# Identity products in TensorE's waits, and a later wait for memsets, in an eight-stage transformer kernel

## The diff under test

TensorE gets further products with the identity, in the norms, in differential attention, band attention, the shared expert, at the last pair of linear attention, in the expert FFN and in the first steps of the last stage. Their results go to PSUM banks that are written anew before they are read. In linear attention the wait for the memsets of `state` and `vals` moves from ahead of the first product to ahead of the first outer product. In one step of the last stage, `turn(n - 1, 1, 0)` is issued ahead of `turn_attention`.

```diff
--- before.py
+++ after.py
@@ -116,6 +116,11 @@
 def keep_busy(core, pe, columns, bank=0):
 
     pe.matmul(core.ps[:, bank, 0:columns], core.ident[:], core.xnT[:, 0:columns], start=True, stop=True)
+
+
+def keep_turning(core, pe, blocks, bank=0):
+
+    pe.matmul(core.ps[:, bank, 0:blocks * P].rearrange("p (b c) -> p b c", b=blocks), core.ident[:], core.ident[:].unsqueeze(1).broadcast_to([P, blocks, P]), start=True, stop=True)
 
 
 def row_statistics(core, dve, src, tiles, done):
@@ -206,6 +211,10 @@
         for t in range(TILES):
             pe.wait_ge(sems.xn_ready, c0 * TILES + t + 1)
             pe.transpose(core.ps[:, 4 + t // 2, (t % 2) * P:(t % 2 + 1) * P], core.xn[:, t], core.ident[:]).then_inc(sems.turned, 1)
+            if t == 1 and result is not None:
+                keep_turning(core, pe, 1, result.spare)
+        if result is not None:
+            keep_turning(core, pe, 2, result.spare)
 
     @block.scalar
     def _(act):
@@ -432,8 +441,9 @@
                     input_here(core, pe, t // 2)
                 pe.matmul(ps[:, t, 0:3 * P], core.xnT[:, t * P:(t + 1) * P], w.wT[:, 0:3 * P], start=True, stop=True).then_inc(S.qkv_psum, 1)
             for t in range(TILES):
-                if t:
-                    keep_busy(core, pe, BANK, 4)
+                keep_busy(core, pe, BANK, 4)
+                if t == 0:
+                    keep_busy(core, pe, BANK // 2, 4)
                 pe.wait_ge(S.rotated, t + 1)
                 for c in range(2):
                     last = pe.transpose(ps[:, 6 + c, t * P:(t + 1) * P], rot[:, t, c * P:(c + 1) * P], core.ident[:])
@@ -450,14 +460,19 @@
                 if n + 1 < STEPS:
                     for u in range(2):
                         score(2 * n + 2 + u)
+                else:
+                    keep_busy(core, pe, BANK, 0)
                 values(n)
                 if n % len(ROUNDS) == 1 and n > len(ROUNDS):
                     turn_outputs(n // len(ROUNDS) - 1)
+            keep_busy(core, pe, BANK // 2 + P, 0)
             turn_outputs(PER - 1)
+            keep_busy(core, pe, BANK, 0)
             pe.wait_ge(S.weighed, PER)
             for t in range(TILES):
                 last = pe.transpose(ps[:, 0, t * P:(t + 1) * P], att[:, t].rearrange("p h d -> p (h d)"), core.ident[:])
             last.then_inc(S.att_turned, 1)
+            keep_busy(core, pe, BANK // 2, 1)
             pe.wait_ge(S.attT_ready, 1)
             for t in range(TILES):
                 pe.matmul(core.y_halves(t), attT[:, t * P:(t + 1) * P], w.wT[:, 3 * P:4 * P], start=True, stop=True).then_inc(S.y_psum, 1)
@@ -659,6 +674,9 @@
             for t in range(TILES):
                 if t + 1 < TILES:
                     score(t + 1)
+                if t == 0:
+                    keep_busy(core, pe, BANK, 7)
+                    keep_busy(core, pe, BANK // 2, 7)
                 pe.wait_ge(S.exp_ready, t + 1)
 
                 if t >= 2:
@@ -755,7 +774,7 @@
             pe.wait_ge(S.shifted, 1)
             keep_busy(core, pe, BANK, 7)
             pe.wait_ge(S.exp_ready, 1)
-            for _ in range(2):
+            for _ in range(4):
                 keep_busy(core, pe, BANK, 7)
 
         @block.scalar
@@ -909,6 +928,8 @@
                     return
                 pe.wait_ge(S.keys_ready, p + 1)
                 pe.wait_ge(S.v_ready, p + 1)
+                if p == 0:
+                    pe.wait_ge(S.zeroed, 1)
                 for t in range(TILES - 1):
                     last = pe.matmul(ps[:, TURN_BANK, t * 2 * VW:(t + 1) * 2 * VW], keys[:, t], vals[:, p % 2, t].rearrange("p h c -> p (h c)"),
                                      start=True, stop=True)
@@ -950,7 +971,6 @@
 
             pe.wait_ge(w.loaded, 16)
             input_here(core, pe, 1)
-            pe.wait_ge(S.zeroed, 1)
             for p in range(-1, PAIRS + 2):
                 project_turned(p + 1)
                 turn_keys(p)
@@ -959,6 +979,8 @@
                 outer_products(p)
                 project(p + 1, G_BANK, w.w_gate, S.gate_ready, S.g_psum)
                 project_out(p - 2)
+                if p == PAIRS - 1:
+                    keep_busy(core, pe, BANK, K_BANK)
                 outputs(p)
                 turn_outputs(p - 1)
 
@@ -1131,6 +1153,8 @@
                 last = pe.matmul(ps[:, ROUTE_BANK, t * E:(t + 1) * E], core.xnT[:, t * P:(t + 1) * P], w.router, start=True, stop=True)
             last.then_inc(S.routed, 1)
             for e in range(E):
+                if e == 1:
+                    keep_busy(core, pe, BANK, DOWN_BANK)
                 for c in range(CH):
                     gate_up(e, c)
                 if e:
@@ -1890,9 +1914,11 @@
                 turn_ffn(n - 3)
                 project(n - 1, 1, 1)
                 if n == 1:
-                    warm(5, 7)
+                    warm(7, 7)
                 turn(n - 1, 0, 0)
                 turn(n - 1, 0, 1)
+                if n == 1:
+                    keep_busy(core, pe, BANK // 2, 7)
                 gate_up(n - 3)
                 if n == 2:
                     warm(1, 7)
@@ -1905,18 +1931,24 @@
                     warm(1, 3)
                 down(n - 3)
                 weigh_values(n - 2, 0)
+                if n == 1:
+                    keep_busy(core, pe, BANK // 2, 7)
                 enter(n)
                 weigh_values(n - 2, 1)
                 if n < 2:
                     warm(1, 7)
+                    keep_busy(core, pe, BANK // 2, 7)
                 project(n, 0, 0)
                 project(n, 0, 1)
                 if n == STEPS + 1:
                     warm(1, 3)
+                if n == STEPS:
+                    turn(n - 1, 1, 0)
                 turn_attention(n - 2)
                 if n == 1:
                     warm(2, 7)
-                turn(n - 1, 1, 0)
+                if n != STEPS:
+                    turn(n - 1, 1, 0)
                 turn(n - 1, 1, 1)
                 if n == STEPS + 1:
                     keep_busy(core, pe, BANK // 4, 3)
```

## The computation

```python
x = L0_attn_x
x = x + _layernorm(_L0_attn_ref(_layernorm(x), Wq, Wk, Wv, Wproj, lambdas))  # differential attention, 16 heads
x = x + _layernorm(_L0_ffn_ref(_layernorm(x), w_gate, w_up, w_down))          # dequantized gated FFN
x = x + _layernorm(_L1_attn_ref(_layernorm(x), WQ, WK, WV))                  # band attention, one head
x = x + _layernorm(_L1_ffn_ref(_layernorm(x), W_shared, W_expert, W_gate, bias))  # shared expert
x = x + _layernorm(_L2_attn_ref(_layernorm(x), w_qkv, w_gate, w_out))        # linear attention, 16 heads of 64
x = x + _layernorm(_L2_ffn_ref(_layernorm(x), router, gating, up, down))     # 8 experts, top 2
x = x + _layernorm(_L3_attn_ref(_layernorm(x), w_qkv, w_out))                # causal attention, 16 heads of 8
x = x + _layernorm(_L3_ffn_ref(_layernorm(x), Wqkv, q_scale, k_scale, Wo, ln_g, ln_b, W1, b1, W2, b2))
# the last one is itself a transformer of 6 layers with attention in windows of 32
```

## The kernel as it stood

| | before |
|---|---|
| median of 3 runs | 745.36 us (738.58 to 749.68) |
| the profiled execution | 738.02 us |
| span on its slowest core (core 7) | 736.8 us |
| spans of the 8 cores | 725.6 to 736.8 us |
| PE busy | 653.2 us (89%) |
| DVE / ACT / POOL busy | 473.3 / 377.2 / 219.9 us |
| chain that ended last | PE 55%, issue 18%, ACT 13%, DVE 6%, POOL 4% |

### Profiler output for the unedited kernel

How to read it: one execution, slowest core, us unless ns; L and a number is a source line. 1 busy time by engine, 2 the same in 40 slices (tenths; PEclk the granted TensorE clock), 3 DMA queues, 4 the chain that set the end, 5 groups by cost and what they waited for, 6 DMA issues and landing times.

```text
span 736.8 us, 19596 instructions; the slowest of 8 cores (725.6 to 736.8 us)
## 1 busy us (share of the span) xinstructions
PE 653.2 (89%) x8160; PEld 430.2 (58%) x8160; DVE 473.3 (64%) x1043; ACT 377.2 (51%) x714; POOL 219.9 (30%) x208
## 2 busy tenths in 40 slices
PE   6878787999879989897879999999999999999895
PEld 4335343788746644454336666677666676666573
DVE  4465554655564574342567888788888887888833
ACT  4654344444342241334345666666666666666543
POOL 3101111000010050122446446445445445444400
PEclk9998998999999996698999999999999999999988
DMA  8970000000000000000001222322322322211100
GB/s 255 323 250 1 0 1 0 2 1 2 1 0 1 1 1 1 0 2 1 0 22 31 64 52 59 92 75 73 92 74 74 90 75 56 77 46 46 31 2 12
DMA packets 12760, 36.59 MB, mean 50 GB/s; under 512 B 2432, under 2 KB 2944, under 8 KB 12288
## 3 DMA queue, kind: packets, MB, share of 16 engines
q1 hardware_dynamic: 12672, 35.34, 16.6%
HBM read 26.48 MB, written 0.20 MB: 36 GB/s over the span
## 4 chain that ended last, share of the span: by engine, by line
PE 55%; issue 18%; ACT 13%; DVE 6%; POOL 4%; POOLq 1%; DVEq 1%; ACTq 0%
PE ps L1731 8%; PE ps L1831 5%; PE ps L1741 3%; PE ps L1783 3%; PE ps L1347 3%; PE ps L1819 2%; ACT L2033 2%; ACT lt_pr L1987 2%; PE ps L1366 2%; PE ps L882 2%; PE ps L927 2%; ACT L2021 2%; PE ps L1378 2%; ACT lt_gl L2026 1%; POOL x L190 1%
## 5 line engine op out<-in xcount | busy, mean ns | idle before, releaser
L1677 POOL TENSOR_TENSOR lt_qb<-lt_qa,lt_qb 128x1024 f32<-128x1024 f32 x36 | 85.1, 2363 | 138.0 <-DVE lt_qb L2076 138.0
L190 POOL TENSOR_SCALAR x<-x,shift 128x128 f32<-128x128 f32 x24 | 16.7, 709 | 227.3 <-DVE mv L127 227.3
L1682 POOL TENSOR_TENSOR lt_rot<-lt_qb,lt_rr 128x1024 f32<-128x1024 f32 x36 | 68.4, 1901 | 30.6 <-ACT lt_rr L315 28.5
L1731 PE MATMUL ps<-w_layer,lt_xT 128*128 128x512 f32 x144 | 73.2, 618 | 4.7 <-ACT lt_xT L1938 3.6
L2073 DVE TENSOR_TENSOR lt_qa<-ps,lt_rope 128x1024 f32<-128x1024 f32 x36 | 43.9, 1220 | 35.7 <-ACT lt_sq L1945 35.7
L118 PE MATMUL ps<-xnT,tables 128*128 128x512 f32 (+2 forms) x116 | 57.8, 620 | 6.3 <-DVE mv L127 6.3
L1945 ACT ACTIVATE lt_sq<-ps 128x1024 f32<-128x1024 f32 x36 | 36.9, 1025 | 48.7 <-PE ps L1731 48.7
L2076 DVE TENSOR_TENSOR lt_qb<-ps,lt_rope 128x512 f32<-128x512 f32 x72 | 46.0, 681 | 0.0
L1463 DVE TENSOR_REDUCE ca_top<-ps 128x2 f32<-128x1024 f32 (+3 forms) x32 | 25.3, 822 | 28.4 <-PE ps L1347 27.9
L2056 DVE TENSOR_REDUCE lt_ss<-lt_sq 128x16 f32<-128x1024 f32 x36 | 43.5, 1208 | 0.0
L1432 ACT ACTIVATE ca_probs<-ps 128x768 f32<-128x768 f32 (+1 forms) x24 | 20.8, 884 | 42.8 <-PE ps L1366 42.8
(11 more groups left out here) (288 smaller groups left out, 1464.6 us busy)
## 6 DMA issues: line engine op xcount, KB each, us to landing
w_layer<-in_layers SPq DMA_DIRECT2D x18, 512.0 KB, 4.1
lt_vals<-lt_vals SPq DMA_DIRECT2D x36, 128.0 KB, 2.4
lt_vals<-lt_vals SPq DMA_DIRECT2D x60, 64.0 KB, 2.3
w_layer<-in_layers SPq DMA_DIRECT2D x6, 576.0 KB, 5.0
w_sublayer<-in_weights SPq DMA_DIRECT2D x1, 3076.0 KB, 29.0
w_sublayer<-in_weights SPq DMA_DIRECT2D x1, 2560.0 KB, 20.3
w_layer<-in_layers SPq DMA_DIRECT2D x6, 384.0 KB, 3.3
tables<-in_tables SPq DMA_DIRECT2D x1, 1779.0 KB, 12.6
```

What stands on the lines that cost most here:

```text
L1677: pool.tensor_tensor(qb[:, c], qa[:, c], qb[:, c], ALU.add)
L1682: pool.tensor_tensor(rot[:, c].rearrange(heads, c=HD), qb[:, c].rearrange(heads, c=HD), rr[:, c].unsqueeze(2).broadcast_to([P, HEADS, HD]) ...
L1731: last = pe.matmul(ps[:, a, :], turned_input(n), weights(n).qkv[:, a * BANK:(a + 1) * BANK], start=True, stop=True)
```

## Forecast, written ahead of the run

TensorE bounds the touched stretches, by its clock when its products are on the path, or by idling and losing clock for what follows. Terms -7 - 1.5 + 1.5 - 1 = -8 us gave 735 us, range 724 to 744.

## Timing with the edit

Change in run time: -1.6%.

The changed kernel took 731.08 us (median of 4 runs, 729.65 to 731.53); the kernel before took 744.01 us in the same comparison (738.58 to 749.68). The ratio is 0.9842, with a 95% interval of 0.9805 to 0.988. The predicted 735 us (724 to 744) holds the measured time, and so does the outcome held most likely, a change within 2%.

A forecast was written before the change was run, and what follows sets the result against it.

The forecast's parts named there:

- The memset wait: First product of linear attention: moving the wait for the memsets takes away up to 1.9 us, counted as -1.5 us.
- The clock's price: Read between cores 3 and 7: 12.5 us of missing clock went with 11.2 us of time, about 0.9 us each.
- the amount: Touched stretches miss 12 us of clock in four places; two thirds return, 8 us of clock and 7 us of time.
- Causal attention: Not edited, about 12 us of missing clock; may fall either way when its start moves, counted as -1 us.
- the base: For the slowest core, -8 us set against the measured runs of the kernel before, giving 735 us.
- the half-clock stretch near 700 us: Last layer's tail, at granted clock 0.50: one of the places given identity products to win clock back.
- The fillers' own price: A filler of 512 columns takes 0.45 us at full clock; most lie in longer waits.
- The overrun of 1 to 2 us: Some fillers run over their waits and cost 1 to 2 us, counted as +1.5 us.

The follow-up runs named there:

- the early products alone: Kernel before with only the identity products of the norms, differential attention, band attention and shared expert added: ratio 0.9974, mean 741.8 us (9 runs).

## Looking back

### Why the prediction was right on the total, and where its steps missed

**The main cause is the clock of TensorE ahead of and into linear attention.** Before, TensorE idled in the waits of the norms, of differential attention, band attention and the shared expert, and then ran at half clock behind them. With identity products in those waits no core falls below full clock there, and linear attention's last K product comes 5.6 us sooner on the median core (178.2 for 183.8 us). The last stage is then entered 6.5 us sooner (346.7 for 353.2 us), and the kernel took 731.08 us for 744.01. With those products taken out of the changed kernel, the half-clock stretches near 54, 88 and 115 us were back, that product came 3.0 us later (181.2 us), and the kernel took 739.1 us (mean of 9 runs), where the kernel before took 742.8 us on that chip and the changed kernel 731 to 733 us on two others. Some 2 to 3 us of these 8 can be the chip's, since cores ran part of the expert FFN at 0.81 of full clock there. That a fall of the clock follows idle time and is undone by work is also what the Trainium skill says ("TensorE: Matmul & The Clock Gate", "What's actually happening": the default is throttled, and activity releases it). The traces agree: 0.50 behind the waits without the products, 1.00 with them. But idle time doesn't always cost the clock: a wait of 2.26 us at the start of the last stage stood on all eight cores of the kernel before, and six kept full clock through it.

**The memset wait: right in its idle time.** The prediction counted up to 1.9 us of idle time. With the wait put back alone, linear attention starts 1.4 us later, after 1.5 us of idle time for the memset, so the term (1.5 us) was of the right size. The clock came on top on one core of eight. The two runs with the wait put back took 734.91 and 737.26 us, more than this explains, and too few to say more, the more so as four cores lost 2.2 to 2.7 us to the 0.81 clock in the expert FFN.

**The clock's price was too high and the amount too small, and by luck the two nearly cancel.** The prediction took 0.9 us of time per microsecond of missing clock, from two cores of one execution, and expected 8 us of clock and 7 us of time back. In the two profiled executions the mean clock of the cores rose from 0.965 to 0.982, which is about 13 us of missing clock (half the time at half clock), and the mean core became 6.0 us shorter (732.8 to 726.8 us): about 0.5 for each. Means over more runs, on two chips (13 runs before, 4 after), say the same: 0.961 to 0.984, 0.023 x 735 = 17 us, for 9.0 us of time (734.8 to 725.8 us). Why it is less was only argued: in the norms TensorE's products are mostly fillers (the identity products), and half clock there costs nothing. Of the 13 us, 9.6 lie ahead of 130 us, where all the half-clock stretches came back and not two thirds, with one near 16 us that the sum had left out, and 3.2 in the last stage. Causal attention gave none: its mean clock was the same in both (0.855 and 0.853 over the cores from 270 to 345 us).

**The spread between cores and the base: not counted.** The slowest core sets the time, and the prediction summed what one core would gain. As means of the runs the time fell from 742.8 to 730.8 us, 12 us, but the mean core by 9 only. The slowest lay 6.7 us above the mean before and 3.8 us after. That this narrowing is the change's work isn't shown: in the 13 runs before, the distance goes from 4.2 to 10.5 us, it is largest where single cores ran at 0.942 to 0.952, and in the two profiled executions it is 4.0 and 3.3 us. The base of the forecast isn't plain either: 8 us less than the median of the runs (745.36 us) is 737, and 8 us less than the profiled execution (738.02 us) is 730.

**Causal attention: sign right, reason open.** The prediction gave it -1 us. From the start of the expert FFN's last gate and up product to the entry of the last stage the median core took 100.6 us before and 97.9 us after, but a second profile of the same changed kernel gave 100.1 us, with a mean clock of 0.821 from 270 to 345 us where the first has 0.853, and single cores of one execution take 92.6 to 99.5 us. The stage's own code is unchanged. So this term isn't shown to be other than chance. Here are two cores of one execution of the changed kernel (core 0, then core 5; the third number from the right is the granted clock):

```profile
270.00:300.00 30.00, 26.52 (x208) 13.17 (x207) 15.07 (x22) 9.65 (x12) 4.78 (x12) 0.94 0.00 1
```

```profile
270.00:300.00 30.00, 27.23 (x164) 13.03 (x168) 12.74 (x17) 7.82 (x9) 3.96 (x10) 0.72 0.00 1
```

The same program runs at 0.94 of full clock on one core and at 0.72 on the other. In this execution it is the largest part of what separates cores (92.6 to 99.5 us, where their spans are 722.6 to 730.1 us), and no experiment here isolated why a core falls on one side.

**The last stage: wrong on its gain, by a term that the prediction left out.** The prediction counted the half-clock stretch near 700 us among those that come back. It did in part: from the last entry of a tile to the end the mean core took 57.3 us for 58.5, and core 7 58.1 for 60.1. But the stretch from the third to the last entry, whose work is unchanged, became longer, 288.0 us for 285.7, by short pauses that move with the number of instructions ahead of them (the section on the hardware shows them). The added products moved them, and the prediction had no term for that. In total the last stage gained nothing: 380.7 us for 381.0. Its edits were still needed. With the last stage put back alone it took 384.6 us, mostly since a half-clock stretch then sits at its beginning on all eight cores (first step 19.6 us for 17.0), and the kernel took 737.0 us (mean of 8 runs). Its end took 57.1 us even so, so the shorter end isn't the work of these edits, and which edit's it is wasn't isolated. And with the early products alone, the 4.2 us won by the end of linear attention were lost again in the last stage (386.4 us for 381.0), so that the kernel took 741.8 us (mean of 9 runs) against 742.8. Gains and repairs come as a set here.

**The fillers' own price: the unit was wrong.** The prediction read 0.45 us for a product of 512 columns. The trace has two records for each f32 product (22 added `keep_busy` calls, 160 - 116 = 44 more records), so one takes 0.9 us. The overrun of 1 to 2 us is not seen at full size: from linear attention's last K product to the first routing product of the expert FFN the changed kernel takes 0.4 us longer (29.2 for 28.8 us, medians), and up to linear attention each stage began sooner, so that no overrun shows there.

### What to carry to other kernels

Look for half-clock stretches behind waits first, and judge a filler by the start of the next stage, on every core, and not by the slowest core's total in one profile. A wait that keeps its clock in one profile isn't safe: the same 2.26 us cost the clock on two of eight cores in one kernel and on all eight in another, with nothing changed at that wait. A change that moves work ahead of a tuned pipeline can take away what the pipeline's own fillers were fitted to: read the first step of each later stage again, since here 4.2 us were won in front and 5.4 us lost behind until those were refitted. Where the slowest of several cores sets the time, look at the mean core too: by the means of the runs it gained 9 us here, where the slowest gained 12.

### What the runs showed of the hardware that was not expected

**TensorE pauses at fixed instruction counts.** In the last stage PE idles 0.45 to 1.6 us with nothing to wait for, at positions in its instruction order that differ by multiples of 256, or one more. Counted over the PE and PEld records of core 0, those of its sequencer with them, such pauses of the kernel before lie at 4539, 5563, 7355, 10171 (remainders 187 by 256), those of the changed kernel at 6075, 7868, 8891, 11707 (187 or 188). On the six cores of each profile that have all their records, all 33 pauses of at least 0.45 us in the kernel before and all 28 in the changed one lie at such a place, the stage's first step left out. Not every such position shows one; most lie within dense runs of small products or right behind them. That the pauses are waits for instructions to be loaded is shown by no row, but the page's instruction queue fits to it, 1.06 MB in 65 packets, or 16.3 KB each, where 16738 records of the changed kernel by 256 are 65.4:

```profile
q8 instruction: 65, 1.06, 0.6%
```

The Trainium skill ("Runtime: NRT & Kernel Launch", "Instruction fetch mechanics") says that instructions come in blocks of 16 KiB, 256 instructions each, and calls the cost of crossing a block "mostly hidden". The counts agree; the cost doesn't in such a run, where one such pause took 0.81 us in the kernel before and one 0.85 us in the changed kernel. So any added instruction, useful or not, moves these pauses in all that follows: the third to the last entry of a tile took 284.9 to 290.2 us over the seven kernels profiled, at unchanged work in that stretch. The pauses over 0.4 us in it sum to 2.7 us on the median core of the kernel with the shortest stretch and to 6.9 us in the one with the longest. With 48 instructions added ahead and the work otherwise the same, the pauses moved as the count says and the stretch took 286.3 us for 288.0.

**A third clock level.** On the chip on which four of the variants ran, the dense products of the expert FFN ran at 0.81 for 3.7 to 15.1 us at a time on four or six cores, with TensorE fully busy in most of these stretches. The changed kernel's first profile has it on cores 6 and 7 for 4.5 us, the kernel before has none. Here is core 0 of the kernel with the wait for the memsets moved back:

```profile
224.00:230.00 6.00, 6.00 (x25) 3.84 (x24) 2.50 (x6) 1.20 (x2) 0.00 (x0) 0.81 0.00 0
230.00:236.00 6.00, 6.00 (x31) 3.85 (x30) 2.50 (x6) 1.48 (x3) 0.00 (x0) 1.00 0.00 0
```

TensorE is busy throughout this stretch, so it isn't the half clock behind waits, and there is no wait that an identity product could fill. It cost about 2 us: the expert FFN took 46.8 to 46.9 us on the cores with it and 44.9 us on the others, in the profile of the kernel with the last stage put back.
